# A causal mask moved from TensorE scores to a GpSimd product of the exponentials

**Trace summary.** How to read it: one execution, slowest core, us unless ns; L and a number is a source line. 1 busy time by engine, 2 the same in 40 slices (tenths; PEclk the granted TensorE clock), 3 DMA queues, 4 the chain that set the end, 5 groups by cost and what they waited for, 6 DMA issues and landing times.

```text
span 430.6 us, 9577 instructions
## 1 busy us (share of the span) xinstructions
PE 416.5 (97%) x3526; PEld 346.8 (81%) x3526; DVE 295.4 (69%) x864; ACT 249.7 (58%) x498; POOL 172.7 (40%) x258
## 2 busy tenths in 40 slices
PE   6999899999999999899999999999999999999996
PEld 5989899999999999656669587697777766667786
DVE  0577698988898887746886356576488777666553
ACT  1143545555566645589863747737466787666662
POOL 2356533365666556710346043142235433444100
PEclk9999999999999999999998899999999999999999
DMA  7998998776899675766686040330421233332111
GB/s 223 241 251 211 208 226 193 166 185 175 193 192 210 167 180 125 134 185 133 157 115 166 2 128 2 75 75 0 75 61 41 48 75 75 88 75 65 44 32 59
DMA packets 80145, 54.40 MB, mean 126 GB/s; under 512 B 64355, under 2 KB 70348, under 8 KB 80003
## 3 DMA queue, kind: packets, MB, share of 16 engines
q1 hardware_dynamic: 80099, 53.80, 53.7%
HBM read 30.66 MB, written 7.94 MB: 90 GB/s over the span
## 4 chain that ended last, share of the span: by engine, by line
PE 74%; DVE 7%; POOL 6%; ACT 4%; DMA 4%; issue 3%; SPq 1%; DVEq 0%; ACTq 0%; POOLq 0%
PE bank L546 11%; PE bank L770 8%; PE bank L772 8%; PE bank L771 8%; PE bank L746 5%; PE bank L747 5%; PE bank L748 5%; PE bank L749 5%; PE bank L750 5%; PE bank L828 2%; DMA xt<-v 2%; DVE x L1250 2%; PE bank L604 2%; PE bank L811 2%; PE bank L809 2%
## 5 line engine op out<-in xcount | busy, mean ns | idle before, releaser
L1404 DVE SCALAR_TENSOR_TENSOR glo<-g,up,ghi 128x512 f16<-128x512 f32 (+2 forms) x108 | 82.2, 767 | 67.5 <-ACT ghi L960 67.4
L951 ACT ACTIVATE g<-bank,b_sb,down 128x512 f32<-128x512 f32 (+2 forms) x108 | 81.0, 753 | 45.7 <-PE bank L750 45.6
L770 PE MATMUL bank<-w2hi,ghi 128*128 128x192 f16 (+2 forms) x414 | 101.9, 246 | 0.0
L771 PE MATMUL bank<-w2lo,ghi 128*128 128x192 f16 (+2 forms) x414 | 101.8, 246 | 0.0
L772 PE MATMUL bank<-w2hi,glo 128*128 128x192 f16 (+2 forms) x414 | 101.8, 246 | 0.0
L960 ACT ACTIVATE ghi<-g,up 128x512 f16<-128x512 f32 (+2 forms) x108 | 75.0, 699 | 0.0
L546 PE MATMUL bank<-wtok_sb,xa_sb 128*128 128x192 f32 x384 | 69.2, 330 | 2.6 <-DMA xa_sb<-in_xa 2.6
L546 PEld LDWEIGHTS bank<-wtok_sb,xa_sb 128*128 128x128 f32 x384 | 61.8, 190 | 2.9 <-DMA xa_sb<-in_xa 2.9
L1098 POOL TENSOR_TENSOR v<-x,v 128x512 f16<-128x512 f32 (+2 forms) x18 | 20.6, 1142 | 93.5 <-ACT v L923 93.4
L1083 POOL TENSOR_TENSOR v<-x,v 128x384 f16<-128x384 f32 x32 | 28.4, 889 | 65.4 <-ACT v L896 65.4
L896 ACT CAST v<-x 128x384 f16<-128x384 f32 x32 | 16.4, 512 | 58.3 <-DVE x L1250 58.3
(11 more groups left out here) (188 smaller groups left out, 857.1 us busy)
## 6 DMA issues: line engine op xcount, KB each, us to landing
xa_sb<-in_xa SPq DMA_DIRECT2D x32, 384.0 KB, 3.6
xb_sb<-in_xb SPq DMA_DIRECT2D x16, 384.0 KB, 5.0
out_ab<-h SPq DMA_DIRECT2D x15, 384.0 KB
aout_sb<-in_aout SPq DMA_DIRECT2D x5, 576.0 KB, 4.7
h<-in_txtb SPq DMA_DIRECT2D x16, 90.0 KB, 4.1
xt<-v SPq DMA_TRANSPOSE x82, 3.4
ain_sb<-in_ain SPq DMA_DIRECT2D x2, 576.0 KB, 5.4
ain_sb<-in_ain SPq DMA_DIRECT2D x3, 288.0 KB, 3.1
```

The costliest lines, as they stand in the source:

```text
L770: eng.matmul(out, hi, w2hi[:, q, :], start=(q == 0), stop=False)
L771: eng.matmul(out, hi, w2lo[:, q, :], start=False, stop=False)
L951: eng.activation(g32[:, u % 4, 0:N], ps_f1[u % 4][:, 0:N], ACT.Gelu, bias=b1_sb[:, q:q + 1], scale=down[:, 0:1]).then_inc(gelu_done, 1)
L1404: eng.scalar_tensor_tensor(glo[:, s % 2, q, 0:N], g32[:, u % 4, 0:N], up[:, 3:4], ghi[:, s % 2, q, 0:N], ALU.mult, ALU.subtract).then_inc( ...
```

**Starting point.**

| | us |
|---|---|
| median of three runs | 431.82 (427.4 to 432.02) |
| the profiled execution: its own time / span | 432.43 / 430.6 |

**Reference program.**

```python
h = concat([patches(x) @ W.T + b, txt], axis=1)          # (32, 273, 192)
n = layernorm(h)
scores = einsum('bsd,btd->bst', n, n) / sqrt(192)
scores = where(col <= row, scores, -1e9)                  # causal
h = h + einsum('bst,btd->bsd', softmax(scores), n)
h = h + ffn(layernorm(h))        # 192 -> 768 -> gelu -> 192; six class rows are routed to experts
```

**Change tried.** For images 0 to 28 the sixth products are left out of the scores. GpSimd builds `keep`, zeros and ones, once, and in each slot multiplies with it the two triangles (128 x 2 x 128) of the float32 exponentials and then those of the float16 ones. The low parts and the values wait for both products. On VectorE `normalise` (two tensor_scalar of 128x192) goes in front of `low_probs`. Images 29 to 31 keep the mask product.

```diff
+        def masked_late(n):
+            return n < NB - 3
+        def masks_before(n):
+            return 2 * min(n, NB - 3)
...
@@ TensorE, scores(n)
-                    product(s[:, col:col + width], xt[:, b], t0, t0 + 128, t0, S)
-                    mask = never_odd if t0 == 128 and n % 2 else never
-                    mm = eng.matmul(s[:, col:col + 128], ident[:, :], mask[:, :], start=False, stop=True)
+                    mm = product(s[:, col:col + width], xt[:, b], t0, t0 + 128, t0, S, masked_late(n))
+                    if not masked_late(n):
+                        mask = never_odd if t0 == 128 and n % 2 else never
+                        mm = eng.matmul(s[:, col:col + 128], ident[:, :], mask[:, :], start=False, stop=True)
...
@@ TensorE, values(n)
                 eng.wait_ge(p_exp, 2 * (n + 1))
+                eng.wait_ge(p_masked, masks_before(n + 1))
                 eng.wait_ge(p_lo, n + 1)
...
@@ GpSimd
+            def blocks(p, at):
+                return p[:, at:at + 2 * PCOL_B].rearrange("p (a n) -> p a n", a=2)[:, :, 0:128]
+            def mask_probs(n):
+                b = n % 2
+                if not valid(n, NB) or not masked_late(n):
+                    return
+                for k, p in enumerate((blocks(p32_all, PCOLS * b), blocks(pp_all[:, :, 0], PW * b))):
+                    eng.wait_ge(p_exp, 2 * n + k + 1)
+                    eng.tensor_tensor(p, p, keep[:, b, :, :], ALU.mult).then_inc(p_masked, 1)
...
@@ GpSimd, slot(i)
+                mask_probs(i)
                 low_parts(i + 3)
                 columns_c(i + 2)
+                if i == -3:
+                    keep_masks()
...
@@ VectorE, slot(i)
                     own_low_probs(i - 1 - CC_SLOT)
+                normalise(i + 3)
                 low_probs(i)
-                normalise(i + 3)
                 first_tile(i + 4)
```

More of the change, by code:

```diff
@@ L149, in build @@
         x32 = sb("x32", [128, 2, 2, D], F32, actx)
-        p32 = sb("p32", [128, 2, PCOLS], F32, actx)
-        pp = sb("pp", [128, 2, PW, 2], F16, actx)
+        p32_all = sb("p32", [128, 2 * PCOLS + 128], F32, actx)
+        pp_all = sb("pp", [128, 2 * PW + 81, 2], F16, actx)
+        keep = sb("keep", [128, 2, 2, 128], F16, actx)
         never_c = sb("never_c", [128, PC], F16, actx)
@@ L167, in build @@
         actx.close()
+        p32 = p32_all[:, 0:2 * PCOLS].rearrange("p (b w) -> p b w", b=2)
+        pp = pp_all[:, 0:2 * PW, :].rearrange("p (b w) r -> p b w r", b=2)
         bctx = ctx.enter_context(ExitStack())
@@ L230, in build @@
         own_mask = sem("own_mask")
+        keep_ready = sem("keep_ready")
+        p_masked = sem("p_masked")
         c_stat = sem("c_stat")
@@ L592, in split_columns, with product @@
                 return r[:, HI:HI + 128], r[:, HI + 128:LO], r[:, LO:LO + 128], r[:, LO + 128:VW]
-            def product(out, X, t0, t1, s0, s1):
+            def product(out, X, t0, t1, s0, s1, last=False):
                 eng.matmul(out, X[:, 0, t0:t1], X[:, 0, s0:s1], start=True, stop=False)
@@ L599, in product @@
                 eng.matmul(out, X[:, 1, t0:t1], X[:, 3, s0:s1], start=False, stop=False)
-                eng.matmul(out, X[:, 3, t0:t1], X[:, 1, s0:s1], start=False, stop=False)
+                return eng.matmul(out, X[:, 3, t0:t1], X[:, 1, s0:s1], start=False, stop=last)
             def weighted(out, hi, lo, row, first, last):
@@ L614, in scores @@
                 eng.wait_ge(xtc_ready, n + 1)
-                if n == 0:
+                if n == NB - 3:
                     eng.wait_ge(masks_ready, 6)
@@ L1036, in scale_c, with keep_masks @@
                 eng.tensor_tensor(rstdc[:, g], vec[:, g], half_neg[0:PC, 0:(1, NC - 1)[k]], ALU.pow).then_inc(c_rstd, 1)
+            def keep_masks():
+                eng.memset(keep[:, :, :, :], 1.0).then_inc(keep_ready, 1)
+                eng.wait_ge(keep_ready, 1)
+                eng.affine_select(out=keep[:, :, :, :], in_=keep[:, :, :, :], compare_op=ALU.is_ge, fill=0.0, base=0,
+                                  pattern=[[0, 2], [0, 2], [1, 128]], channel_multiplier=-1).then_inc(keep_ready, 1)
+                eng.wait_ge(keep_ready, 2)
+                eng.memset(keep[0:HB, 1, 1, HB:128], 0.0).then_inc(keep_ready, 1)
+                eng.memset(keep[HB:128, 1, 1, 0:HB], 1.0).then_inc(keep_ready, 1)
+                eng.wait_ge(keep_ready, 4)
+            def blocks(p, at):
[7 more added lines that the diff above has]
+                    eng.tensor_tensor(p, p, keep[:, b, :, :], ALU.mult).then_inc(p_masked, 1)
             def own_masks():
```

**Effect.** New time over old: 1.0269, so slower.

The change made the kernel slower: 441.52 us (median of four runs, 439.9 to 442.73) against 430.38 us, a ratio of 1.0269 with a 95% interval from 1.0221 to 1.0317.

What follows compares the result with a forecast made beforehand. The prediction took TensorE to bound the kernel in the attention slots. It summed -3.5 us for removed products and +6 us for late values to about +2.5 us, giving 434 us, range 426 to 443.

Steps and rivals of the forecast that it cites:

- The missing TensorE products give at most 3.5 us: TensorE, attention slots: 58 mask products removed, each advancing the chain by 0.06 us, gain at most 3.5 us, 0.8% of the time.
- Two masks of about 0.6 us each: GpSimd, each attention slot: a 256-column product estimated at 0.6 us by width, from 1.78 us for 768 columns.
- A GpSimd product holds up the normalisation, and in front of the low parts that falls onto the path to the values: VectorE: two normalisations took 0.64 us alone, 1.97 beside a GpSimd product; placed before the low parts, such waits delay values.
- the pair that took 0.64 us: VectorE, trace before: two normalisations that the prediction read as running alone, against 1.97 us beside a GpSimd product.
- In the 16 slots with second-layer statistics values come late by 0.4 us each, 6 us in all: Attention slots where VectorE runs late, roughly 16: values start about 0.4 us late, costing 6 us.
- In the other slots the normalisation is through before the masks and the chain just fits: Remaining slots: VectorE has idle time; exponentials, masks, low parts and hand-overs just fit into 2.98 us of token products.
- slower by over 1%: Whole kernel: predicted outcome of a time more than 1% longer, chance 0.37.
- within 1%: Whole kernel: predicted outcome of a time changed by no more than 1%, chance 0.45.

**Why the direction was right and the size too small.**

**Main cause.** The masks and the waits for them cost 15.5 us (441.5 us after, 426.0 us with both left out), against a gain of some 4.6 us. They put the low parts behind the end of GpSimd's masks twice over: by the wait for masked numbers, and because GpSimd's products hold up VectorE's normalisation, which now stands in front of the low parts. In the attention stage of the kernel after, the values waited for the low parts for 17.6 us in all, before for 0.5. The hold-up alone is enough for most of the loss: with GpSimd multiplying tiles that nobody waits for, the kernel still took 439.8 us, while with powers of 128x2 numbers in their place on GpSimd, which take no less time there but left VectorE alone, and nobody waiting, it took 429.8 us. The ratios, each to the kernel before on the same chip, make a ladder: 0.9895 without masks, 0.9975 with GpSimd's time alone, 1.0205 with the hold-up as well, 1.0269 with the waits too. The hold-up is thus 2.3% (about 10 us), GpSimd's time in its queue 0.8%, and the waits on top 0.6%; the intervals overlap in the first step (0.9838 to 0.9951 and 0.9944 to 1.0006) and in the last (1.0148 to 1.0261 and 1.0221 to 1.0317).

What the waits add on top of the hold-up is not what they cost without it. With the normalisation put back behind the low parts neither was held up (371 and 627 ns), and the kernel took 464.2 us. So it is not shown that taking away the hold-up alone would give anything back.

Point by point:

- *The missing TensorE products give at most 3.5 us.* It agrees in size: without masks, and with the new order on VectorE, the kernel ran at 0.9895 of the time before (0.9838 to 0.9951), 2 to 7 us.
- *Two masks of about 0.6 us each.* They took 0.66 and 0.68 us.
- *A GpSimd product holds up the normalisation, and in front of the low parts that falls onto the path to the values.* Right in mechanism: in the trace after, one normalisation took 617 ns instead of 372, and the low parts begin just behind the end of the second mask, in most slots even in the kernel where no wait for the masks stands in front of them. The Trainium skill, SBUF — State Buffer, section "Who interferes with whom", says that a tensor_scalar in its two-port mode contends with GpSimd, and any VectorE instruction with two SBUF inputs contends with a GpSimd instruction that reads SBUF, and that the one that comes second waits. The trace agrees: a scalar_tensor_tensor with both inputs in SBUF, put in for the normalisation, was held from 0.74 to 1.57 us a pair, one with an input in PSUM stayed at 0.74 beside a mask. One reading of the prediction was off: the pair that took 0.64 us was not alone, two GpSimd instructions on 128x2 numbers ran beside it. With powers of 128x2 numbers in place of the masks the pair kept its 0.66 us.
- *In the 16 slots with second-layer statistics values come late by 0.4 us each, 6 us in all.* The sum agrees: from image 9 to image 24 the lag behind the kernel without masks grew from 6.67 to 13.57 us, by 6.9. It was uneven, 0.2 to 0.75 us a slot, and over 0.5 at seven images; at five of them (11, 13, 15, 17 and 19) GpSimd reached the masks only 0.6 to 1.5 us after the first exponential.
- *In the other slots the normalisation is through before the masks and the chain just fits.* **This is the step that failed.** The term was set to zero and measured about 9.5 us: the lag was already 6.67 us at image 9 and grew by 2.8 more from image 24 to 28. The normalisation was not through before the masks: in 27 of the 29 masked slots the pair took 1.0 us or more instead of 0.66. Nor did the chain fit, for want of room for the hand-overs: in image 26, where GpSimd started its masks 0.08 us after the first exponential, the values still began 3.19 us after the token products (176.63 to 179.82), and the slot took 5.17 us instead of 4.96. But a slot like this loses only 0.2 us, and images 4, 5, 7, 8 and 25 lost no more, though the pair was held there too. Most of the 9.5 us came at a few images: 1.5 us up to image 0, 0.8 at image 1, 1.6 each at images 3, 6 and 27, 0.8 at 28. At images 0, 1, 6 and 27 GpSimd was not free and began the masks 0.8 to 1.9 us after the first exponential; in image 1 the exponentials ended at 34.19 us, but scales (three instructions, 1.9 us) stood in front of the masks, which began at 35.41. At image 3 the low parts themselves took 1.23 us instead of 0.63, beside a GpSimd product of 128x384.

So the sum should have read about -4.6 + 15.5 = +10.9 us where it read -3.5 + 6 = +2.5. The forecast of 434 us was 7.5 us short, with the measured 441.5 near the upper end of its range, and "slower by over 1%" came second to "within 1%" in its chances.

The order that the change chose on VectorE was not the mistake. With the normalisation back behind the low parts the kernel took 464.2 us: VectorE then stood idle in front of the low parts for 31 us in all instead of 1.9. The held normalisation at least fills the time in which the masks run. What stays open is the price of the wait without any hold-up in the chosen order: the run meant for it, with powers of 128x2 numbers for the masks and with the waits (455.9 us), moved the hold-up onto the low parts, which took 1161 ns instead of 638. One part of the price can be read. From the end of the low parts to the first value product it took 0.25 us or more at every image from 1 to 28 in each kernel with the waits, and as little as 0.10 in each kernel without them. At 0.16 us a slot that is an estimated 4.5 us; with the waits image 28 came 4.3 us later than with the hold-up alone (190.79 and 186.50). Why one wait more takes so long wasn't tested.

The two profiled spans differ by 8.5 us and the lag at image 28 behind the kernel before is 14.1 (190.79 against 176.71). Some of it comes back at the end of the attention stage, where the lag at the last image is 11.8 us. Of the rest this much can be seen: in the second layer of the trace before, TensorE's granted clock was 0.50 (1.2 of 2.4 GHz) from 234 to 240 us, after a stretch of float32 products 64 columns wide, while the trace after stayed at 1.00 throughout. There products 512 columns wide followed each other at 0.43 us, at the full clock at 0.21 to 0.22. With the stretches beside it (0.86 from 232 to 234, 0.93 from 240 to 242) that is about 6.8 us at half the clock, an estimated 3.4 us of time, which is about what lies between 11.8 and 8.5. The same fall stands in the trace with the hold-up alone (438.0 us in span, against 439.1 after), so there too the spans show less of the waits than the attention stage does.

**What to carry to other kernels.**

Before moving work to GpSimd, look at what VectorE runs at that moment, not at GpSimd's free share: here its products of 128x256 held VectorE's tensor_scalar pairs at 1.0 to 1.5 us instead of 0.66, and the profile books this as VectorE's busy time, so compare the mean ns of the same operation in both traces. A signal from GpSimd can release VectorE just as GpSimd starts its next product, so look at what GpSimd has ready there: with powers for masks, and waits for them, 24 of 29 low parts took over 1.2 us instead of 0.63, with the normalisation behind the low parts none did. And a new stage in a chain that was covered with 0.5 us to spare must be checked in the plainest slots too, and for when its engine is free: there it cost 9.5 us in all, against 6.9 in the crowded ones.

**What the hardware showed that was not expected.**

- For scalar_tensor_tensor the place of the operands decided: a pair of 128x192 took 0.74 us beside a GpSimd mask when one input was in PSUM, and 1.12 to 1.64 us, wherever it was held, when both were in SBUF. The float32-to-float16 subtraction of the low parts, with two SBUF inputs, went from 0.64 to 1.16 us on average beside GpSimd's product of 128x384.
- A GpSimd power of 128x2 numbers, 0.70 us long, did not hold up VectorE at all: normalisation pairs inside it took 0.66 us. It was the power that took longer, 1.07 to 1.30 us, where VectorE's low parts ran beside it. The Trainium skill, SBUF — State Buffer, section "SBUF: two separate sides", has the pair of ports taken "for the whole instruction"; for this small instruction the trace doesn't show that, and the measurement decides.
